# Order of VectorE's step in a three-pass attention and expert kernel: the probabilities' remainder first, the softmax scale folded into W_Q and b_Q, one negated maximum

## Chip, cores and metric

One core of a Trainium2 chip. The metric is device time in microseconds of one launch of the whole kernel, median over runs. The engines are TensorE (PE), VectorE (DVE), ScalarE (ACT), GpSimd (POOL) and SyncE (SP, which issues the DMAs).

## What is computed

A block with adaptive layer norm, causal attention and a mixture of eight low-rank experts, in float32, for 2 sequences of 1024 tokens of width 256, with 16 heads of width 128. Cut to what matters:

```python
h = layernorm(x) * (1 + ca) + sa
q, k, v = (einsum("bpd,hde->bphe", h, W) + b for W, b in ((W_Q, b_Q), (W_K, b_K), (W_V, b_V)))
scores = einsum("bqhe,bkhe->bhqk", q, k) / sqrt(128)
attn = softmax(where(causal, scores, -100000.0))
x = x + ga * (einsum(z = attn @ v, W_O) + b_O)
h = layernorm(x) * (1 + cb) + sb
x = x + gb * sum over the top 2 of 8 experts of (weight * h @ Wa[e] @ Wb[e])
```

## The kernel before

**Precision.** Every product of float32 matrices is made of three matmuls of rounded parts: each operand is split into a rounded high part and the remainder (`_hi`, `_lo`), and hi*hi, hi*lo and lo*hi are added up in PSUM. The probabilities are split the same way into two float16 halves (`halves`), scaled by 32768.

**Stages.** `prepare` (lines 266 to 467) makes the modulation, the statistics and the split weights of the first pair of heads. `attend` (471 to 1272) runs over 8 pairs of heads; pair 0 and pair 7 are written out, pairs 1 to 6 are a hardware loop. `experts` (from 1276) follows.

**Inside a pair.** There are four units u = 0..3, one for each (sequence, head of the pair), and in each unit eight steps q = 0..7, one for each tile of 128 queries. For causal attention tile q has q+1 blocks of 128 keys. The five engines each have their own instruction list with the same walk over (u, q), and meet through counting semaphores. Besides its tile a step has "pieces" (`PIECES_EVEN`, `PIECES_ODD`, lines 38 to 42): projections of the next unit's q and k (`proj`), values (`v`, units 1 and 3), output projections (`wo`, units 0 and 2), and the products with the values (`z`; k = 1 at step 4 is the second half of the unit before, k = 0 at step 5 the first half of this one).

The way of one tile q:
- TensorE, `score` (line 821), in step q-2: into one of two PSUM tiles `s_tiles[q % 2]`; so it waits until the exponential of tile q-2 has been taken (`exp_done`, line 822).
- VectorE, `maximum` (line 1085), in step q-2: an instruction that adds the mask to the diagonal block and also gives its maximum (`m_diag`, line 1091; the trace shows it as a custom instruction and an accumulator read), a reduce over the q blocks in front (`m_rest`, 1094), and a third one that combines both and multiplies by -SCALE (`neg_max`, 1098).
- ScalarE, `exponential` (line 981), in step q-1: exp(SCALE * s + neg_max) into `probs`, with the row sum.
- VectorE, `invert` (line 1101), in step q-1: 1 / row sum.
- GpSimd, `half_hi` (line 680), in step q-1: the rounded half of the normalized probabilities (685), then `inv_scaled` (687).
- VectorE, `half_lo` (line 1132), in step q: the remainder, from `probs` and the rounded half; it waits for both GpSimd instructions.
- SyncE, `transposed` (line 640): two DMA transposes into `pT`, which TensorE's `z` pieces read.

**VectorE's step** (line 1230) is, in order: `maximum` of tile q+2 (AHEAD = 2), `invert` of tile q+1, the remainders of the pieces (`lo_projection`, `lo_z`), in unit 2 after q = 2 the chain `bound` that sizes the next pair's values, and `half_lo` of tile q last.

**GpSimd's step** (line 726) begins, at (1,0), with splitting w_o; at (2,0) with splitting the next pair's W_V; at (3,0) with splitting its W_Q and W_K (each a copy, line 716, and a subtraction, line 718, of 128x512). Only then comes `half_hi` of tile q+1, and last the values' halves (`halve_values`, 701 and 703) or the addition of an output projection (`add_projected`, 695).

Of the kernel before, what the change touches and what calls it, by code (L numbers as in the profile page):

```python
# [5 lines left out]
P = 128  # L6
# [4 lines left out]
QT = SEQ // P  # L11
# [254 lines left out]
def prepare(nc, sb, sem, g):  # L266
# [6 lines left out]
    with ExitStack() as scope:  # L273
# [23 lines left out]
        ones_ready, wv_squared, bound_in, norm_psum = (sem(n) for n in ("ones_ready", "wv_squared", "bound_in", "first_norm_psum"))  # L297
        chain = sem("prep_chain")
# [5 lines left out]
        with nc.Block() as block:  # L304
# [16 lines left out]
            def _(pool):  # L321
# [7 lines left out]
                for half in range(2):  # L329
                    t = slice(HT * half, HT * (half + 1))  # L330
                    pool.wait_ge(var_ready, half + 1)
                    pool.tensor_tensor(rstd[:, t], var[:, t], power[:, t], ALU.pow).then_inc(guess_ready, 1)
                for kind in range(3):
# [5 lines left out]
            def _(act):  # L339
                act.wait_ge(cond_in, 16)  # L340
                nc.scalar.activation(cexp[:, :, :], condT[:, :, :], ACT.Exp, scale=-1.0).then_inc(c_exp, 1)
                for kind in range(3):
                    act.wait_ge(w_in[kind], 16)
                    nc.scalar.activation(w_qkv[0][:, kind, :, :].rearrange("p c n -> p (c n)"), raw[:, part(kind)],
                                         ACT.Copy).then_inc(whi_ready, 1)
# [55 lines left out]
            def _(dve):  # L401
# [61 lines left out]
                dve.wait_ge(bias_in, 16)  # L463
                bound_values(nc, v, link, g, norm_bank[:, 0:2 * DH], 0)
# [6 lines left out]
def attend(nc, sb, sem, g):  # L471
# [11 lines left out]
    with ExitStack() as scope:  # L483
# [3 lines left out]
        def split(name, shape):  # L487
# [17 lines left out]
        m_diag, m_rest, neg_max, row_sum, inv_sum, inv_scaled = (  # L505
            sbl(n, [P, SLOTS]) for n in ("m_diag", "m_rest", "neg_max", "row_sum", "inv_sum", "inv_scaled"))
# [10 lines left out]
                 "raw_qkv_in", "raw_o_in", "mask_zero", "mask_ready", "w_hi", "w_split",  # L517
                 "scores", "partial_max", "max_ready", "exp_done", "inv_ready", "inv_scaled",
# [106 lines left out]
        with nc.Block() as block:  # L625
# [52 lines left out]
            def _(pool):  # L678
# [47 lines left out]
                def pair(i, first, last):  # L726
                    for u, q, _, _, more in schedule(first, last):
# [4 lines left out]
                        if (u, q) == (2, 0) and not last:  # L732

                            wait_apart(pool, pool_spare, (S["raw_qkv_in"], 16 * (i + 1)), (S["v_psum"], v_to(i, 1, 3)))
                            split_weights(raw_qkv[:, 2, :], w_of(2), wsplit_to(i, 1))
                        if (u, q) == (3, 0) and not last:
                            for kind in range(2):
# [241 lines left out]
            def _(act):  # L979
                act_spare = (S["mask_ready"], [act.alloc_register(f"act_until_{n}") for n in range(2)])  # L980
                def exponential(i, u, q):
# [6 lines left out]
                                         scale=SCALE, accum_out=row_sum[:, s:s + 1]).then_inc(S["exp_done"], 1)  # L988
# [92 lines left out]
            def _(dve):  # L1081
                dve_spare = (S["mask_ready"], [dve.alloc_register(f"dve_until_{n}") for n in range(2)])
                v = nc.vector

                def maximum(i, u, q):
                    s = q % SLOTS
                    t = s_tiles[q % 2]
                    n = tiles_to(i, u, q)
                    wait_apart(dve, dve_spare, (S["scores"], n))
                    diag = t[:, q * P:(q + 1) * P]  # L1090
                    v.tensor_tensor_reduce(out=diag, in0=diag, in1=mask[:, :], scale=1.0, scalar=-3e38, op0=ALU.add,  # L1091
                                           op1=ALU.max, accum_out=m_diag[:, s:s + 1]).then_inc(S["partial_max"], 1)
                    if q:
                        v.tensor_reduce(out=m_rest[:, s:s + 1], in_=t[:, 0:q * P], axis=AX.X,  # L1094
                                        op=ALU.max).then_inc(S["partial_max"], 1)
                    wait(dve, S["partial_max"], (2 * QT - 1) * UNITS * i + (2 * QT - 1) * u + 2 * q + 1)
                    other = m_rest if q else m_diag
                    v.tensor_scalar(neg_max[:, s:s + 1], m_diag[:, s:s + 1], other[:, s:s + 1], -SCALE,  # L1098
                                    ALU.max, ALU.mult).then_inc(S["max_ready"], 1)
# [130 lines left out]
                def pair(i, first, last):  # L1230
                    for u, q, pieces, ahead, more in schedule(first, last):
                        if ahead:
                            maximum(*after(i, u, q, AHEAD))
                        if more:
                            invert(*after(i, u, q, 1))
# [7 lines left out]
                        half_lo(i, u, q)  # L1243
# [484 lines left out]
```

## Time and profile before

| | us |
|---|---|
| median of 3 runs | 1035.24 |
| lowest and highest | 1029.88 and 1036.47 |
| the profiled execution | 1034.97 |
| its span, first to last instruction | 1033.2 |

| engine | busy us | share of the span |
|---|---|---|
| TensorE, matmuls | 936.6 | 91% |
| TensorE, weight loads | 739.0 | 72% |
| VectorE | 809.6 | 78% |
| GpSimd | 658.8 | 64% |
| ScalarE | 481.6 | 47% |

How to read it: weight loads overlap matmuls, and the matmuls' ends are modelled, so they overlap each other a little. TensorE's mean granted clock over the span is 0.974 of full speed. A wait is listed as "engine line waited for <- who released it", and idle time of an engine that nobody waits for costs nothing. "issue" is time in which an engine waited for nothing that the profile shows.

### The profile page before, as it was taken

The page shows a single profiled execution, that of the slowest core. Times are in us where ns is not written, and L with a number is a line of the kernel's source. Part 1 is how long each engine was busy: PE and PEld are TensorE (multiplying, and loading weights), DVE is VectorE, ACT ScalarE, POOL GpSimd, SP SyncE. Part 2 cuts the span into 40 slices and gives each one's busy share as a digit, 9 for nine tenths or more (in the row PEclk, how much of TensorE's full clock was granted, in tenths as well). Part 3 has the DMA queues.
Part 4 walks back from the last instruction along what each step waited for, and adds up shares of the span by engine and source line. Part 5 has one row for each costly group of instructions (what it writes and reads, how often), then busy time and mean ns, then how long its engine had stood idle before and what let it go on. Part 6 is the DMA issues. An engine that isn't in the chain of part 4 may idle for free. (4 is left out here: it accounts for less than half of the span.)

```text
span 1033.2 us, 20161 instructions
## 1 busy us (share of the span) xinstructions
PE 936.6 (91%) x5441; PEld 739.0 (72%) x5441; DVE 809.6 (78%) x2114; ACT 481.6 (47%) x953; POOL 658.8 (64%) x851
## 2 busy tenths in 40 slices
PE   5889898989999999999999999999999995888997
PEld 5677676767777677777777777777777674667886
DVE  7588786887788778877887788778879978677666
ACT  2465454544554455445554454445544443233432
POOL 2468675766676767676767676767676776244534
PEclk9899999999999999999999999999999997798999
DMA  5255455555544454445544554455445572420001
GB/s 174 58 89 96 89 132 89 95 91 97 127 93 90 91 129 96 89 87 128 101 84 87 128 101 85 89 128 99 87 86 102 133 134 55 77 72 1 22 21 41
DMA packets 322102, 94.80 MB, mean 92 GB/s; under 512 B 312433, under 2 KB 318705, under 8 KB 321905
## 3 DMA queue, kind: packets, MB, share of 16 engines
q1 hardware_dynamic: 322032, 94.08, 44.1%
q14 instruction: 51, 0.41, 0.1%
q8 instruction: 19, 0.31, 0.1%
HBM read 16.42 MB, written 2.10 MB: 18 GB/s over the span
## 5 line engine op out<-in xcount | busy, mean ns | idle before, releaser
L685 POOL TENSOR_SCALAR halves<-probs,inv_sum 128x128 f16<-128x128 f32 (+7 forms) x256 | 222.8, 870 | 256.2 <-issue 171.4
L1137 DVE SCALAR_TENSOR_TENSOR halves<-probs,inv_scaled,halves 128x128 f16<-128x128 f32 (+7 forms) x256 | 264.5, 1033 | 45.3 <-POOL inv_scaled L687 45.0
L987 ACT ACTIVATE probs<-s_tile,neg_max 128x128 f32<-128x128 f32 (+7 forms) x256 | 188.9, 738 | 200.1 <-DVE neg_max L1098 199.3
L1094 DVE TENSOR_REDUCE m_rest<-s_tile 128x1 f32<-128x128 f32 (+6 forms) x224 | 153.1, 684 | 0.0
L814 PE MATMUL s_tile<-k_hi,q_hi 128*128 128x512 f32 (+3 forms) x384 | 139.5, 363 | 13.7 <-ACT probs L987 13.2
L814 PE MATMUL z_bank<-pT,v_hi 128*128 128x512 f16 (+3 forms) x384 | 127.2, 331 | 23.1 <-DMA pT<-halves 22.0
L815 PE MATMUL s_tile<-k_lo,q_hi 128*128 128x512 f32 (+3 forms) x384 | 134.2, 349 | 0.0
L816 PE MATMUL s_tile<-k_hi,q_lo 128*128 128x512 f32 (+3 forms) x384 | 133.5, 348 | 0.0
L815 PE MATMUL z_bank<-pT,v_hi 128*128 128x512 f16 (+3 forms) x384 | 126.7, 330 | 0.0
L816 PE MATMUL z_bank<-pT,v_lo 128*128 128x512 f16 (+3 forms) x384 | 123.3, 330 | 0.0
L814 PE MATMUL p_bank<-h_hi,w_qkv_hi 128*128 128x512 f32 x256 | 104.2, 407 | 15.0 <-POOL w_qkv_lo L718 10.0
L1091 DVE CUSTOM_DVE_ANT_0 s_tile<-s_tile,mask 128x128 f32<-128x128 f32 x256 | 74.6, 291 | 53.9 <-PE s_tile L816 52.5
L815 PE MATMUL p_bank<-h_lo,w_qkv_hi 128*128 128x512 f32 x256 | 101.5, 397 | 0.0
L816 PE MATMUL p_bank<-h_hi,w_qkv_lo 128*128 128x512 f32 x256 | 100.9, 394 | 0.0
L814 PEld LDWEIGHTS s_tile<-k_hi,q_hi 128*128 128x128 f32 x384 | 73.6, 192 | 31.5 <-ACT probs L987 21.8
L695 POOL TENSOR_TENSOR acc<-acc,projected 128x512 f32<-128x512 f32 x60 | 92.8, 1546 | 0.0
L814 PEld LDWEIGHTS z_bank<-pT,v_hi 128*128 128x128 f16 x384 | 37.8, 98 | 67.5 <-issue 40.4
L814 PE MATMUL p_bank<-w_o_hi,z_hi 128*128 128x256 f32 x256 | 77.5, 303 | 9.1 <-DVE z_lo L1145 4.7
L687 POOL TENSOR_SCALAR inv_scaled<-inv_sum 128x1 f32<-128x1 f32 x256 | 84.9, 332 | 0.0
L703 POOL TENSOR_TENSOR v_lo<-x_first,v_hi 128x512 f16<-128x512 f32 x64 | 78.1, 1220 | 5.5
L815 PEld LDWEIGHTS s_tile<-k_lo,q_hi 128*128 128x128 f32 x384 | 73.9, 193 | 8.5
L816 PEld LDWEIGHTS s_tile<-k_hi,q_lo 128*128 128x128 f32 x384 | 73.4, 191 | 8.5
(228 smaller groups left out, 2264.2 us busy)
## 6 DMA issues: line engine op xcount, KB each, us to landing
pT<-halves SPq DMA_TRANSPOSE x512, 2.6
raw<-in_wqkv SPq DMA_DIRECT2D x7, 768.0 KB, 4.9
raw<-in_wo SPq DMA_DIRECT2D x8, 256.0 KB, 2.9
out<-acc SPq DMA_DIRECT2D x3, 512.0 KB, 3.0
acc<-in_x SPq DMA_DIRECT2D x2, 512.0 KB, 4.9
wm<-in_wmod SPq DMA_DIRECT2D x1, 1024.0 KB, 9.0
acc<-in_x SPq DMA_DIRECT2D x1, 1024.0 KB, 11.2
raw<-in_wa SPq DMA_DIRECT2D x1, 1024.0 KB, 5.3
```

The costliest lines, as they stand in the source:

```text
L685: pool.tensor_scalar(halves[s][:, 0, 0:q + 1, :], probs[s][:, 0:(q + 1) * P].rearrange("p (k n) -> p k n", n=P), inv_sum[:, s:s + 1], P_SC ...
L687: pool.tensor_scalar(inv_scaled[:, s:s + 1], inv_sum[:, s:s + 1], P_SCALE, None, ALU.mult).then_inc(S["inv_scaled"], 1)
L695: pool.tensor_tensor(dst, dst, projected[k % 2][:, :], ALU.add).then_inc(S["wo_added"], 1)
L703: pool.tensor_tensor(lo, v_out[k % 2], hi, ALU.subtract).then_inc(S["v_lo"], 1)
L814: mm(dst, a[0], b[0], start=start, stop=False)
L815: mm(dst, a[0], b[1], start=False, stop=False)
L816: return mm(dst, a[1], b[0], start=False, stop=stop)
L987: nc.scalar.activation(probs[s][:, 0:w], s_tiles[q % 2][:, 0:w], ACT.Exp, bias=neg_max[:, s:s + 1], scale=SCALE, accum_out=row_sum[:, s:s ...
L1091: v.tensor_tensor_reduce(out=diag, in0=diag, in1=mask[:, :], scale=1.0, scalar=-3e38, op0=ALU.add, op1=ALU.max, accum_out=m_diag[:, s:s + ...
L1094: v.tensor_reduce(out=m_rest[:, s:s + 1], in_=t[:, 0:q * P], axis=AX.X, op=ALU.max).then_inc(S["partial_max"], 1)
L1137: v.scalar_tensor_tensor(out=halves[s][:, 1, 0:q + 1, :], in0=probs[s][:, 0:(q + 1) * P].rearrange("p (k n) -> p k n", n=P), scalar=inv_sc ...
```

## The change

VectorE's step becomes: `half_lo` of tile q, the masking of tile q+2, `invert` of tile q+1, `maximum` of tile q+2, and then the pieces. The mask is added by a plain two-input addition, and one reduce over all q+1 blocks gives the negated maximum. SCALE moves out of the softmax: GpSimd multiplies the raw W_Q of each pair by it (in `prepare` ahead of the first split, in the loop at (2,0) behind the split of W_V), VectorE multiplies b_Q once, and ScalarE's exponential has no scale.

```diff
@@ prepare, gpsimd, behind the two powers @@
+                pool.wait_ge(w_in[0], 16)
+                pool.tensor_scalar(raw[:, part(0)], raw[:, part(0)], SCALE, 1.0, ALU.mult, ALU.mult).then_inc(wq_scaled, 1)
@@ prepare, scalar, loop over kinds @@
                     act.wait_ge(w_in[kind], 16)
+                    if kind == 0:
+                        act.wait_ge(wq_scaled, 1)
@@ prepare, vector @@
                 dve.wait_ge(bias_in, 16)
+                v.tensor_scalar(biases[:, 0, :], biases[:, 0, :], SCALE, None, ALU.mult)
@@ attend, gpsimd, pair @@
                             split_weights(raw_qkv[:, 2, :], w_of(2), wsplit_to(i, 1))
+                            pool.tensor_scalar(raw_qkv[:, 0, :], raw_qkv[:, 0, :], SCALE, 1.0, ALU.mult, ALU.mult).then_inc(S["wq_scaled_in"], 1)
                         if (u, q) == (3, 0) and not last:
+                            wait(pool, S["wq_scaled_in"], i + 1)
@@ attend, scalar, exponential @@
                     nc.scalar.activation(probs[s][:, 0:w], s_tiles[q % 2][:, 0:w], ACT.Exp, bias=neg_max[:, s:s + 1],
-                                         scale=SCALE, accum_out=row_sum[:, s:s + 1]).then_inc(S["exp_done"], 1)
+                                         accum_out=row_sum[:, s:s + 1]).then_inc(S["exp_done"], 1)
@@ attend, vector @@
+                def mask_diagonal(i, u, q):
+                    wait_apart(dve, dve_spare, (S["scores"], tiles_to(i, u, q)))
+                    diag = s_tiles[q % 2][:, q * P:(q + 1) * P]
+                    v.tensor_tensor(diag, diag, mask[:, :], ALU.add).then_inc(S["masked"], 1)
+
                 def maximum(i, u, q):
                     s = q % SLOTS
-                    t = s_tiles[q % 2]
-                    n = tiles_to(i, u, q)
-                    wait_apart(dve, dve_spare, (S["scores"], n))
-                    diag = t[:, q * P:(q + 1) * P]
-                    v.tensor_tensor_reduce(out=diag, in0=diag, in1=mask[:, :], scale=1.0, scalar=-3e38, op0=ALU.add,
-                                           op1=ALU.max, accum_out=m_diag[:, s:s + 1]).then_inc(S["partial_max"], 1)
-                    if q:
-                        v.tensor_reduce(out=m_rest[:, s:s + 1], in_=t[:, 0:q * P], axis=AX.X,
-                                        op=ALU.max).then_inc(S["partial_max"], 1)
-                    wait(dve, S["partial_max"], (2 * QT - 1) * UNITS * i + (2 * QT - 1) * u + 2 * q + 1)
-                    other = m_rest if q else m_diag
-                    v.tensor_scalar(neg_max[:, s:s + 1], m_diag[:, s:s + 1], other[:, s:s + 1], -SCALE,
-                                    ALU.max, ALU.mult).then_inc(S["max_ready"], 1)
+                    wait(dve, S["masked"], tiles_to(i, u, q))
+                    v.tensor_reduce(out=neg_max[:, s:s + 1], in_=s_tiles[q % 2][:, 0:(q + 1) * P], axis=AX.X,
+                                    op=ALU.max, negate=True).then_inc(S["max_ready"], 1)
@@ attend, vector, pair @@
                     for u, q, pieces, ahead, more in schedule(first, last):
+                        half_lo(i, u, q)
+                        if ahead:
+                            mask_diagonal(*after(i, u, q, AHEAD))
+                        if more:
+                            invert(*after(i, u, q, 1))
                         if ahead:
                             maximum(*after(i, u, q, AHEAD))
-                        if more:
-                            invert(*after(i, u, q, 1))
...
                         if not last and (u, q) == NORMS_AT:
                             bound(i)
-                        half_lo(i, u, q)
@@ attend, vector, the first AHEAD tiles @@
                 for q in range(AHEAD):
+                    mask_diagonal(0, 0, q)
                     maximum(0, 0, q)
```

## Rows read from the trace of the kernel before

**Rows 1.** The page's busy times: engine, busy us (share of the span), instructions.

```profile
PE 936.6 (91%) x5441; PEld 739.0 (72%) x5441; DVE 809.6 (78%) x2114; ACT 481.6 (47%) x953; POOL 658.8 (64%) x851
```

**Rows 2.** Waits, whole span: total us, times, longest us (PEld is TensorE's weight load).

```profile
DVE halves L1137 <- POOL inv_scaled L687: 45.0, 22, 3.4
PE z_bank L814 <- DMA pT<-halves: 22.0, 14, 3.2
PEld s_tile L814 <- ACT probs L987: 21.8, 27, 3.4
PE p_bank L814 <- POOL w_qkv_lo L718: 10.0, 7, 1.5
```

**Rows 3.** Busy time of one loop pair's stretch, then TensorE's clock, DMA share, GB/s.

```profile
core 0: us, PE busy (x) PEld busy (x) DVE busy (x) ACT busy (x) POOL busy (x), PEclk, DMA share, GB/s
411.70:516.50 104.80, 99.24 (x585) 76.73 (x584) 84.11 (x221) 52.14 (x106) 73.04 (x98) 1.00 0.50 101
```

**Rows 4.** Groups by line and shape, whole span: count, busy us, mean ns, idle before.

```profile
L1091 DVE CUSTOM_DVE_ANT_0 s_tile<-s_tile,mask 128x128 f32<-128x128 f32 x256 | 74.6, 291 | 53.9 <-PE s_tile L816 52.5
...
L1098 DVE TENSOR_SCALAR neg_max<-m_diag,m_rest 128x1 f32<-128x1 f32 x224 | 48.0, 214 | 7.9
...
L1094 DVE TENSOR_REDUCE m_rest<-s_tile 128x1 f32<-128x896 f32 x32 | 34.7, 1085 | 0.0
...
L1094 DVE TENSOR_REDUCE m_rest<-s_tile 128x1 f32<-128x512 f32 x32 | 21.8, 682 | 0.0
```

**Rows 5.** Timeline of VectorE, units 2 and 3, q = 1: start us, duration us, [idle before].

```profile
411.45 0.29 DVE L1091 CUSTOM_DVE_ANT_0 s_tile<-s_tile,mask 128x128 f32<-128x128 f32 x1
...
412.24 0.21 DVE L1098 TENSOR_SCALAR neg_max<-m_diag,m_rest 128x1 f32<-128x1 f32 x1
...
414.11 0.73 DVE L1137 SCALAR_TENSOR_TENSOR halves<-probs,inv_scaled,halves 128x256 f16<-128x256 f32 x1 [1.59 <-POOL inv_scaled L687]
...
442.19 1.43 DVE L1137 SCALAR_TENSOR_TENSOR halves<-probs,inv_scaled,halves 128x256 f16<-128x256 f32 x1 [3.28 <-POOL inv_scaled L687]
```

**Rows 6.** Timeline of GpSimd: unit 2 of the pair, then unit 1 of the next.

```profile
408.47 1.66 POOL L701 CAST v_hi<-x_first 128x512 f16<-128x512 f32 x1
...
411.32 0.67 POOL L716 CAST w_qkv_hi<-raw 128x512 fp32r<-128x512 f32 x1
...
413.80 0.21 POOL L687 TENSOR_SCALAR inv_scaled<-inv_sum 128x1 f32<-128x1 f32 x1
...
492.98 0.21 POOL L687 TENSOR_SCALAR inv_scaled<-inv_sum 128x1 f32<-128x1 f32 x1
```

**Rows 7.** Timeline: exponential of tile 3 (unit 2), TensorE's score(5) in units 2, 3, 1.

```profile
413.63 0.68 ACT L987 ACTIVATE probs<-s_tile,neg_max 128x512 f32<-128x512 f32 x1
...
414.91 0.40 PE L814 MATMUL s_tile<-k_hi,q_hi 128*128 128x512 f32 x1
...
442.99 0.39 PE L814 MATMUL s_tile<-k_hi,q_hi 128*128 128x512 f32 x1
...
494.33 0.40 PE L814 MATMUL s_tile<-k_hi,q_hi 128*128 128x512 f32 x1
```

**Rows 8.** Timeline, unit 2: end of `bound`, TensorE's score(7), z piece 0, output projection.

```profile
418.68 1.29 DVE L263 TENSOR_SCALAR biases<-biases,v_scale  x1 [0.18 <-DVE v_scale L261]
...
422.90 0.50 PE L814 MATMUL s_tile<-k_hi,q_hi 128*128 128x512 f32 x1
...
426.22 0.38 PE L814 MATMUL z_bank<-pT,v_hi 128*128 128x512 f16 x1 [1.67 <-DMA pT<-halves]
...
428.18 0.34 PE L814 MATMUL p_bank<-w_o_hi,z_hi 128*128 128x256 f32 x1
```

**Rows 9.** Timeline of `prepare`: ScalarE, GpSimd, TensorE, and VectorE's last instruction.

```profile
11.12 0.61 ACT L346 ACTIVATE squares<-raw 128x512 fp32r<-128x512 f32 x1
...
13.29 1.02 POOL L332 TENSOR_TENSOR rstd<-var,power 128x4 f32<-128x4 f32 x1 [5.42 <-DVE var L433]
...
16.67 5.38 PE L396 MATMUL z_bank<-wm,cwide 128*128 128x256 f32 x16
...
25.80 0.15 DVE L414 COPY mod<-p_bank 128x4 f32<-128x4 f32 x1
```

More of the change, by code:

```diff
@@ L297, in prepare @@
         ones_ready, wv_squared, bound_in, norm_psum = (sem(n) for n in ("ones_ready", "wv_squared", "bound_in", "first_norm_psum"))
+        wq_scaled = sem("wq_scaled")
         chain = sem("prep_chain")
@@ L504, in attend @@
         mask = sbl("mask", [P, P])
-        m_diag, m_rest, neg_max, row_sum, inv_sum, inv_scaled = (
-            sbl(n, [P, SLOTS]) for n in ("m_diag", "m_rest", "neg_max", "row_sum", "inv_sum", "inv_scaled"))
+        neg_max, row_sum, inv_sum, inv_scaled = (
+            sbl(n, [P, SLOTS]) for n in ("neg_max", "row_sum", "inv_sum", "inv_scaled"))
         x_first, xn_first = g["x_first"], g["xn_first"]
@@ L516, in attend @@
                  "gates_ready", "weighed", "res_ready", "var2_ready", "guess2", "xn2_ready", "h2_T", "h2_full", "h2_lo", "squared",
-                 "raw_qkv_in", "raw_o_in", "mask_zero", "mask_ready", "w_hi", "w_split",
-                 "scores", "partial_max", "max_ready", "exp_done", "inv_ready", "inv_scaled",
+                 "raw_qkv_in", "raw_o_in", "mask_zero", "mask_ready", "w_hi", "w_split", "wq_scaled_in",
+                 "scores", "masked", "max_ready", "exp_done", "inv_ready", "inv_scaled",
                  "half_hi", "half_lo", "wv_squares", "norm_psum", "v_bound", "bound_chain", "z_psum", "z_hi", "z_lo",
```

## Prediction

> **What bounds the kernel now.** I read the page first, then the waits, one stretch of the steady loop, and the timelines of single steps. TensorE is busy for 936.6 us of a span of 1033.2 [rows 1], and over one pair of heads for 99.24 of 104.80 us at full clock [rows 3]. So TensorE's own order of work sets the time, and the other engines count only where they make it wait. The reader is to see in the waits how little there is to win: 22.0 us for transposed probabilities, 21.8 us for exponentials, 10.0 us for split weights, and VectorE's own 45.0 us for GpSimd, which today costs TensorE nearly nothing [rows 2]. A change pays if it shortens the first of these, and costs if it turns the last into a wait of TensorE. In what follows a step q is one tile of queries; u is the unit (batch, head), of which a pair has four.
>
> **What the edits cost in themselves.** Each tile loses the tail `m_diag`, `m_rest` and `neg_max`: the last is 214 ns, 256 times. The reduce takes one block of 128 more: from 682 ns at 512 columns to 1085 ns at 896 [rows 4] is 134 ns a block. The masked addition reads the same two tiles as the custom instruction's 291 ns and is not in this trace; I bound it between 0.15 us and that 0.29 us and take 0.29, the same operands. From the start of the masking to the negated maximum I get 0.29 + 0.05 + 0.68 = 1.02 us for tile 3, against 1.00 us before (the masking started at 411.45 and `neg_max` ended at 412.45) [rows 5]. So as a latency the new form is a draw, and the 55 us of `neg_max` come back as 256 blocks of 134 ns (34 us) and a lost overlap. ScalarE's `scale` costs nothing in either form. The Trainium skill, VectorE: DVE Perf Modes, section Rules for kernel authors, asks to minimize the number of instructions. By that rule alone the change is a gain; VectorE waits 45.0 us for GpSimd [rows 2] and does not set the time, so a shorter instruction list would by itself move nothing here.
>
> Scaling W_Q is a new GpSimd instruction on 128x512 f32 in each pair but the last, at (2,0), ahead of `half_hi(1)`. The trace has a cast of that size at 0.67 us [rows 6]; an elementwise one with two inputs is the upper bound, 1.43 us at most by the length of the held instruction in [rows 5]. I take 0.7 us. b_Q costs one small instruction.
>
> In the prologue the scale stands in GpSimd's queue behind the second power, which ends at 13.29 + 1.02 = 14.31 us, so it ends near 15.0. ScalarE's first weight cast, which waits for it, starts now at about 9.3 (`squares` starts at 11.12 and takes 0.61, with three casts of that length ahead of it), so 5.7 us later. Queued behind on ScalarE are two casts and `squares`, on TensorE the norms and the modulation. Their last matmul ends at 16.67 + 5.38 = 22.05 now; shifted by 5.7, less a DMA wait of half a microsecond, it ends at 27.2, and the gates' copy at 27.8. The block ends with VectorE at 25.95 now [rows 9]. I take +2 us; the ends are 0 and 5.7.
>
> **The moved remainder.** Before, VectorE's step q was: maximum(q+2), invert(q+1), pieces, half_lo(q). Now half_lo(q) stands first. It waits for GpSimd's half_hi(q), and behind it are queued the masking and maximum of tile q+2, hence ScalarE's exponential, hence TensorE's score(q+4), which needs exp(q+2) because there are two score tiles. At q = 1 GpSimd is late in three units of four, since a weight split stands at (u,0) ahead of its half_hi(1). In unit 2 the split starts at 411.32 and inv_scaled(1) ends at 414.01 [rows 6]. VectorE had masked tile 3 at 411.45 and then waited 1.59 us at half_lo(1), harmlessly; in unit 3 it waited 3.28 us [rows 5]. After the change tile 3 is behind that wait.
>
> The steps for unit 2. GpSimd's chain gets longer by the scale (+0.7) and shorter because half_lo(7) no longer runs beside its `v_hi`, which took 1.66 us where a cast of its size takes 0.67 [rows 6]: 1.0 us off, less 0.3 for half_lo(0), which takes that place. Net zero, so half_lo(1) starts at 414.05. Add 0.73 (half_lo) [rows 5], 1.02 (mask and maximum), 0.05 to ScalarE, 0.78 (exp: 0.68 and the accumulator's tail) and 0.03: the exponential is there at 416.65. TensorE wanted score(5) at 414.91 [rows 7]. It stalls **1.7 us**.
> Unit 1: release at 493.19 [rows 6] - 0.7 = 492.5, plus a half_lo(1) of 1.43 us (it meets the addition of `projected`, as in unit 3's row), plus 1.9: 495.8. Score(5) was at 494.33 [rows 7]: **1.5 us**.
> Unit 3: release at 442.1, just ahead of half_lo(1) at 442.19 [rows 5], less 0.7: 441.4, plus 3.3: 444.7. Score(5) was at 442.99, but TensorE's wait for the split weights (1.5 us at the longest [rows 2]) shrinks by the same 0.7; net **1.7 us**.
>
> The Trainium skill, SBUF - State Buffer, section Who interferes with whom, says that a VectorE instruction with two SBUF inputs and a GpSimd instruction that reads SBUF exclude each other, and that the later one waits in full. That is how I read the 1.66 and the 1.43 us [rows 5, 6]. Without such exclusion the 0.7 us of relief would be gone and half_lo(1) would be short in units 1 and 3; the two nearly cancel, and the sum would stand within 3 us of mine.
>
> Unit 2 has more behind it. Before, VectorE had maxima 3 and 4 done when it entered `bound` (which ended at 419.97) [rows 8]; half_lo(2) and half_lo(3) came after, and TensorE waited 1.67 us for their transposes. Now half_lo(2) is early, but `bound` begins later: half_lo(2) at 416.7, maximum(4) done at 418.4 (0.2 us more of stall), q_lo 0.7, `bound` 3.4: 422.6. Then half_lo(3) 0.9, maximum(5) 1.3, exp(5) 0.9 give 425.7 for score(7), which TensorE (at 422.90 + 1.9) wants at 424.8: 0.95 us. The transposes are now in time: the 1.67 us are won. half_lo(5) waits for its half_hi, and z_lo of the second half falls to 431.5, while the out-projection that needs it stood at 428.18 [rows 8] and is now at 428.18 + 1.2: 2.1 us of wait. Unit 2: 1.7 + 0.2 + 0.95 - 1.67 + 2.15 = **3.3 us**.
>
> Two small terms I carry as estimates, worked out in the same way over the steps around them: q_lo at step 7 is 0.3 us later, since half_lo(7), the masking and a one-block longer maximum now stand ahead of it, and TensorE needs its bank at once: 4 x 0.3 = 1.2. At the loop's turn half_lo(7) is no longer in front of maximum(2): -0.4.
>
> **Sum.** A pair: 1.5 + 3.3 + 1.7 + 1.2 - 0.4 = 7.3 us; seven pairs 51. The last pair has the split of w_o only: 1.5 + 0.9 = 2.4. Prologue 2. Together 55.5 us. The profiled execution had 1035.0 us about its span of 1033.2, and the median of the runs is 1035.24, so the two are the same to 0.3 us: 1035 + 55.5 = **1090.5 us**, 5.4% slower.
>
> **The rivals.**
> 1. *The residue ahead pays, faster.* If the two-tile cushion covers q = 1, what stays is the 1.67 us of transposes and the 0.4 us at the turn, seven times, against 2 us of prologue: 1035 - 14.5 + 2 = 1022.5 us. For it: the 22.0 us of [rows 2]. Against it: from exp(3) ending at 414.40 to score(5) at 414.91 there is half a microsecond of slack [rows 7], and the masking moves from 411.45 to 414.8. It decides if maximum(3) is less than 0.5 us later than exp(3) needs. Chance 0.13.
> 2. *No change.* GpSimd comes free much sooner (half_hi(1) starts 1.5 to 2 us earlier since VectorE stands idle and leaves it alone); the stalls of units 1 and 2 vanish, unit 3 keeps 1.7 minus the won transposes. 1035 + 7 x (1.7 - 1.67) + 2 = 1037 us. Against it: the casts and subtractions of the split are near their free length already (0.67 us [rows 6]). Chance 0.13.
> 3. *Only the first stalls.* VectorE catches up inside each unit (it has some 20 us of idle time in a pair [rows 3]), and only units 1 to 3 pay at score(5), with half_lo(1) at its free 0.5 us: 0.6 + 1.7 + 0.8 = 3.1 a pair, 22 in seven, and 2: 1059 us. Chance 0.24.
> 4. *My forecast*, 1075 to 1110 us: chance 0.42. Past it, where the late z_lo spreads or the scale takes 1.4 us (+0.7 in each of seven pairs for each stall it reaches, up to +15): 1105 to 1120, chance 0.08.
> That the change does not do what it says is not a case: the wait of half_lo is written ahead of the masking.
>
> **How the numbers follow.** A measurement of this kernel tells about 1% from no change. Faster 0.13 (rival 1), same 0.13 (rival 2), slower 0.74 (0.24 + 0.42 + 0.08). The range starts at 1030, inside rival 2's spread, and ends at 1112; it leaves out rival 1 and the far end, about 0.2. My forecast's own range is 1075 to 1110.
>
> **What would show it.** In the profile after: VectorE waiting for GpSimd's inv_scaled well over 45 us, nearly all ahead of the masking of tile 3 or 4; TensorE waiting for exponentials at score(5) of units 1 to 3 (1.5 to 2 us each, some 35 us together where 21.8 and less stand now); the wait of z_bank for pT near zero; a loop pair of about 112 us; VectorE's wait for scores nearly gone. The reduce at 1024 columns should take 1.22 us. If the pair stays at 104.8 us and the wait for exponentials stays near 20, rival 1 or 2 holds and the cushion was larger than I read it. If the wait at q = 1 is there but z_lo of unit 2 costs nothing, it is rival 3.

## The result and the profile after

The changed kernel is slower: median 1056.22 us of 4 runs (1053.46 to 1059.48) against 1033.5 us of 4 runs of the kernel before on the same chip, ratio 1.0223 with an interval of 1.0169 to 1.0276. That is +22.7 us where +55.5 was forecast; the interval leaves open whether it is more than 2%. The profiled execution took 1053.52 us about a span of 1051.7.

The page of the kernel after, busy times and the groups that answer to [rows 1, 4] (out<-in by count, then busy us, mean ns of one, idle time before and its releaser):

```profile
PE 940.9 (89%) x5441; PEld 738.1 (70%) x5441; DVE 798.8 (76%) x1635; ACT 479.2 (46%) x953; POOL 577.3 (55%) x859
...
L1140 DVE SCALAR_TENSOR_TENSOR halves<-probs,inv_scaled,halves 128x128 f16<-128x128 f32 (+7 forms) x256 | 266.6, 1041 | 122.1 <-POOL inv_scaled L693 106.1
...
L1101 DVE TENSOR_REDUCE neg_max<-s_tile 128x1 f32<-128x128 f32 (+7 forms) x256 | 193.9, 757 | 0.4
...
L1096 DVE TENSOR_TENSOR s_tile<-s_tile,mask 128x128 f32<-128x128 f32 x256 | 74.1, 290 | 23.6 <-PE s_tile L824 23.5
```

VectorE issues 479 instructions fewer and is 10.8 us less busy; TensorE has the same work and a longer span. GpSimd is the surprise: 577.3 us, 81.5 less than in [rows 1], although it got eight scalings more.

The waits of the kernel after (total us, times, longest us):

```profile
DVE halves L1140 <- POOL inv_scaled L693: 106.1, 118, 3.8
...
PEld s_tile L822 <- ACT probs L995: 66.3, 48, 3.5
...
PE s_tile L822 <- ACT probs L995: 49.5, 45, 3.1
...
PE p_bank L822 <- DVE z_lo L1148: 12.0, 16, 1.9
```

Read against [rows 2]: VectorE waits 106.1 us for GpSimd where it waited 45.0; the weight loads wait 66.3 us for exponentials instead of 21.8. The 22.0 us for transposed probabilities and the 10.0 us for split weights are gone. The 22.0 us were not spread evenly: seven waits of 1.3 to 1.7 us stood in unit 2 of pairs 0 to 6 (11.3 us together), and the other 10.7 us elsewhere, 3.24 in unit 0 of pair 1 and 6.2 in the last pair. Two of them, TensorE's timeline of the kernel before:

```profile
164.02 0.58 PE L814 MATMUL z_bank<-pT,v_hi 128*128 128x512 f16 x1 [3.24 <-DMA pT<-halves]
...
845.73 0.38 PE L814 MATMUL z_bank<-pT,v_hi 128*128 128x512 f16 x1 [1.84 <-DMA pT<-halves]
```

One pair of the kernel before, from `squares` of ScalarE in unit 2 to the same instruction of the next pair (columns as in [rows 3], the last but two is the granted clock):

```profile
413.11:517.46 104.35, 98.79 (x581) 76.28 (x580) 83.68 (x218) 52.12 (x106) 72.67 (x97) 1.00 0.49 101
```

Two pairs of the kernel after, cut at the same instruction; then 3 us behind the same long idle gap of TensorE (2.27 us) in each of the two, and 2.5 us behind a short one (0.91 us):

```profile
313.23:421.62 108.39, 99.43 (x581) 76.09 (x580) 82.45 (x158) 51.90 (x107) 62.23 (x98) 1.00 0.50 97
421.62:531.57 109.95, 100.99 (x581) 77.37 (x580) 82.47 (x158) 51.91 (x106) 62.24 (x98) 0.98 0.49 96
...
345.55:348.55 3.00, 2.99 (x14) 2.48 (x15) 2.74 (x6) 1.51 (x4) 2.87 (x5) 1.00 0.33 66
...
453.90:456.90 3.00, 2.97 (x9) 2.50 (x10) 2.75 (x6) 1.44 (x3) 2.85 (x5) 0.50 0.33 66
...
424.50:427.00 2.50, 2.50 (x12) 1.95 (x12) 2.44 (x4) 0.52 (x1) 1.65 (x2) 1.00 0.30 62
```

Six such stretches, from pair 0 to pair 6, took 652.3 us, 108.72 each on average; before it was 104.85. They are not alike. The first took 107.22 us against 106.96, since the kernel before stood 3.24 us for transposes in it. The other five took 104.35 to 104.60 us before; after, three took 108.39 to 108.48 at the full clock, and two 109.75 and 109.95, because TensorE's clock fell in them behind the gap of 2.27 us. So a pair costs 4.0 us more at the full clock and 5.4 to 5.6 where the clock falls. Over the six, TensorE's busy time rose from 98.92 to 100.13 us a pair; the rest of the +3.87 is idle.

6 x 3.87 = 23.2 us. Up to the first `squares`, in unit 2 of the first pair, the kernel after lost 0.4 us. From the last one on it was 5.1 us shorter: 2.1 up to the first matmul of the experts (911.7 before, 933.2 after), and 3.0 in the experts, which the change doesn't touch and whose granted clock was 0.97 against 0.95. 23.2 + 0.4 - 5.1 = 18.5 is the difference of the two spans.

Where the idle time of a pair lies, TensorE's timeline of the kernel after (start, length, [idle before <- releaser]); the first three are in unit 2, the next three in unit 3, the last two in units 0 and 1 of the next pair:

```profile
424.49 0.50 PE L822 MATMUL s_tile<-k_hi,q_hi 128*128 128x512 f32 x1 [0.91 <-ACT probs L995]
...
428.17 0.50 PE L822 MATMUL s_tile<-k_hi,q_hi 128*128 128x512 f32 x1 [0.99 <-ACT probs L995]
...
438.03 0.36 PE L822 MATMUL p_bank<-w_o_hi,z_hi 128*128 128x256 f32 x1 [0.70 <-DVE z_lo L1148]
...
453.93 0.80 PE L822 MATMUL s_tile<-k_hi,q_hi 128*128 128x512 f32 x1 [2.27 <-ACT probs L995]
454.52 0.63 PE L823 MATMUL s_tile<-k_lo,q_hi 128*128 128x512 f32 x1
454.95 0.63 PE L824 MATMUL s_tile<-k_hi,q_lo 128*128 128x512 f32 x1
...
478.96 0.50 PE L822 MATMUL s_tile<-k_hi,q_hi 128*128 128x512 f32 x1 [1.03 <-ACT probs L995]
...
508.39 0.50 PE L822 MATMUL s_tile<-k_hi,q_hi 128*128 128x512 f32 x1 [0.55 <-ACT probs L995]
```

And what released them, VectorE's timeline of the kernel after (an ordinary step of unit 1, then steps 1 to 3 of unit 2, then step 1 of unit 3):

```profile
404.90 0.15 DVE L1107 RECIPROCAL inv_sum<-row_sum 128x1 f32<-128x1 f32 x1
405.03 1.09 DVE L1101 TENSOR_REDUCE neg_max<-s_tile 128x1 f32<-128x896 f32 x1
406.40 1.02 DVE L1140 SCALAR_TENSOR_TENSOR halves<-probs,inv_scaled,halves 128x768 f16<-128x768 f32 x1 [0.28 <-POOL inv_scaled L693]
...
421.96 0.73 DVE L1140 SCALAR_TENSOR_TENSOR halves<-probs,inv_scaled,halves 128x256 f16<-128x256 f32 x1 [3.71 <-POOL inv_scaled L693]
422.61 0.29 DVE L1096 TENSOR_TENSOR s_tile<-s_tile,mask 128x128 f32<-128x128 f32 x1
422.81 0.15 DVE L1107 RECIPROCAL inv_sum<-row_sum 128x1 f32<-128x1 f32 x1
422.94 0.69 DVE L1101 TENSOR_REDUCE neg_max<-s_tile 128x1 f32<-128x512 f32 x1
424.56 1.57 DVE L1140 SCALAR_TENSOR_TENSOR halves<-probs,inv_scaled,halves 128x384 f16<-128x384 f32 x1 [0.94 <-POOL inv_scaled L693]
...
428.22 0.46 DVE L256 SCALAR_TENSOR_TENSOR size_of<-size_of,h_bound 128x1 f32<-128x1 f32 x1
...
429.46 0.23 DVE L263 TENSOR_SCALAR biases<-biases,v_scale  x1 [0.18 <-DVE v_scale L261]
...
450.71 1.42 DVE L1140 SCALAR_TENSOR_TENSOR halves<-probs,inv_scaled,halves 128x256 f16<-128x256 f32 x1 [3.71 <-POOL inv_scaled L693]
452.05 0.29 DVE L1096 TENSOR_TENSOR s_tile<-s_tile,mask 128x128 f32<-128x128 f32 x1
```

The chain is the forecast one. In unit 2 VectorE stands 3.71 us at half_lo(1), then masks tile 3; ScalarE takes its exponential at 423.66, and score(5) starts at 424.49, 0.91 us after TensorE wanted it. In unit 3 the same wait is followed by a half_lo(1) of 1.42 us, the exponential starts at 453.10, and score(5) is 2.27 us late; the matmuls behind it run at the lower clock in this pair.

GpSimd ahead of that release in unit 2, timeline of the kernel after:

```profile
416.58 0.61 POOL L707 CAST v_hi<-x_first 128x512 f16<-128x512 f32 x1
...
420.49 0.62 POOL L742 TENSOR_SCALAR raw<-raw 128x512 f32<-128x512 f32 x1
421.20 0.48 POOL L691 TENSOR_SCALAR halves<-probs,inv_sum 128x256 f16<-128x256 f32 x1
421.64 0.21 POOL L693 TENSOR_SCALAR inv_scaled<-inv_sum 128x1 f32<-128x1 f32 x1
...
424.43 1.28 POOL L701 TENSOR_TENSOR acc<-acc,projected 128x512 f32<-128x512 f32 x1
```

`v_hi` takes 0.61 us where it took 1.66 beside half_lo(7) [rows 6]. VectorE's half_lo(2), which starts 0.13 us after GpSimd's addition at 424.43, is stretched to 1.57 us; the same form takes 0.62 us in e12 (at 415.19). That agrees with the Trainium skill, SBUF - State Buffer, section Who interferes with whom, by which the later one of such a pair waits for the earlier one.

### The profile page after: what moved, and what is told of

The parts are those of the page before. It is cut to its first block and busy times, and to the rows that moved or that the text cites. A ratio compares the mean times of both kernels' runs of the same rounds, so it can differ in the third digit from the quotient of the medians.

```text
span 1051.7 us, 19496 instructions
## 1 busy us (share of the span) xinstructions
PE 940.9 (89%) x5441; PEld 738.1 (70%) x5441; DVE 798.8 (76%) x1635; ACT 479.2 (46%) x953; POOL 577.3 (55%) x859
## 5 line engine op out<-in xcount | busy, mean ns | idle before, releaser
L691 POOL TENSOR_SCALAR halves<-probs,inv_sum 128x128 f16<-128x128 f32 (+7 forms) x256 | 190.5, 744 | 361.7 <-issue 258.0
L1140 DVE SCALAR_TENSOR_TENSOR halves<-probs,inv_scaled,halves 128x128 f16<-128x128 f32 (+7 forms) x256 | 266.6, 1041 | 122.1 <-POOL inv_scaled L693 106.1
L1101 DVE TENSOR_REDUCE neg_max<-s_tile 128x1 f32<-128x128 f32 (+7 forms) x256 | 193.9, 757 | 0.4
L822 PE MATMUL s_tile<-k_hi,q_hi 128*128 128x512 f32 (+3 forms) x384 | 142.3, 371 | 49.6 <-ACT probs L995 49.5
L822 PEld LDWEIGHTS s_tile<-k_hi,q_hi 128*128 128x128 f32 x384 | 74.2, 193 | 75.7 <-ACT probs L995 66.3
L1096 DVE TENSOR_TENSOR s_tile<-s_tile,mask 128x128 f32<-128x128 f32 x256 | 74.1, 290 | 23.6 <-PE s_tile L824 23.5
L709 POOL TENSOR_TENSOR v_lo<-x_first,v_hi 128x512 f16<-128x512 f32 x64 | 82.7, 1292 | 5.5
L822 PE MATMUL p_bank<-w_qkv_hi,h_hi 128*128 128x256 f32 x256 | 76.2, 298 | 5.8 <-DVE q_lo L1125 4.2
L1125 DVE SCALAR_TENSOR_TENSOR k_lo<-p_bank,biases,k_hi 128x512 fp32r<-128x512 f32 x64 | 47.7, 746 | 40.2 <-ACT k_hi L1004 40.2
L701 POOL TENSOR_TENSOR acc<-acc,projected 128x512 f32<-128x512 f32 x60 | 76.9, 1282 | 0.0
```

The costliest lines, as they stand in the source:

```text
L691: pool.tensor_scalar(halves[s][:, 0, 0:q + 1, :], probs[s][:, 0:(q + 1) * P].rearrange("p (k n) -> p k n", n=P), inv_sum[:, s:s + 1], P_SC ...
L701: pool.tensor_tensor(dst, dst, projected[k % 2][:, :], ALU.add).then_inc(S["wo_added"], 1)
L709: pool.tensor_tensor(lo, v_out[k % 2], hi, ALU.subtract).then_inc(S["v_lo"], 1)
L822: mm(dst, a[0], b[0], start=start, stop=False)
L1096: v.tensor_tensor(diag, diag, mask[:, :], ALU.add).then_inc(S["masked"], 1)
L1101: v.tensor_reduce(out=neg_max[:, s:s + 1], in_=s_tiles[q % 2][:, 0:(q + 1) * P], axis=AX.X, op=ALU.max, negate=True).then_inc(S["max_ready ...
```

## The experiments

Medians beside 1032.5 to 1033.5 us of the kernel before on the same chips. TensorE's idle gaps over 0.15 us in one pair come to 5.5 us before and 8.96 after; "pair" is the mean of the six stretches (104.85 and 108.7).

| run | start and edit | us | ratio to before, interval | pair, us |
|---|---|---|---|---|
| e1 | before, remainder first | 1144.29 | 1.1085 [1.1053, 1.1117] | 119.3 |
| e2 | after, old order | 1044.05 | 1.0102 [1.0076, 1.0128] | 106.4 |
| e3 | after, splits at step 4 | 1059.06 | 1.0250 [1.0224, 1.0276] | 108.2 |
| e4 | after, half_lo(1) last | 1049.41 | 1.0155 [1.0125, 1.0186] | 108.3 |
| e5 | after, invert behind maximum | 1152.39 | 1.1169 [1.1146, 1.1193] | 120.8 |
| e6 | after, no scaling | 1056.01 | 1.0231 [1.0207, 1.0254] | 108.7 |
| e7 | before, remainder, invert, maximum | 1050.82 | 1.0198 [1.0175, 1.0220] | 107.75 |
| e8 | before, half_lo(2) ahead of `bound` | 1033.23 | 1.0006 [0.9990, 1.0023] | 104.8 |
| e9 | after, small splits | 1021.05 | 0.9884 [0.9857, 0.9911] | 103.83 |
| e10 | before, small splits | 1010.90 | 0.9792 [0.9771, 0.9813] | 101.97 |
| e11 | before, half_lo(3) ahead of the pieces | 1031.61 | 0.9983 [0.9964, 1.0002] | 104.8 |
| e12 | before, invert ahead of maximum | 1025.30 | 0.9928 [0.9907, 0.9950] | 103.7 |

### Order or instructions: e1 and e2

```diff
@@ e1, from before @@
                     for u, q, pieces, ahead, more in schedule(first, last):
+                        half_lo(i, u, q)
...
-                        half_lo(i, u, q)
```

> The kernel before with one edit: half_lo(q) stands first in VectorE's step; masking, maximum, scale as before. Theory A (the order alone makes the loss: the wait of half_lo(1) for GpSimd's weight splits now stands ahead of the maximum of tile 3): about +17 us against before, 1045 to 1056, a loop pair of 107 to 109 us, waits of TensorE for exponentials well above those of before. Theory B (the new instructions make the loss): within 5 us of before. In both, GpSimd's busy time falls by about 80 us, if it was half_lo beside its own instructions that lengthened them.

```diff
@@ e2, from after @@
-                        half_lo(i, u, q)
                         if ahead:
                             mask_diagonal(*after(i, u, q, AHEAD))
+                            maximum(*after(i, u, q, AHEAD))
                         if more:
                             invert(*after(i, u, q, 1))
-                        if ahead:
-                            maximum(*after(i, u, q, AHEAD))
...
+                        half_lo(i, u, q)
```

> The changed kernel with half_lo(q) put back last in VectorE's step (and maximum ahead of invert): only the plain masking, the single negated maximum, and SCALE in W_Q and b_Q remain. Theory A: 1033 to 1040 us, that is the prologue's 2 us and nothing or little more; GpSimd's busy time stays near 660 us. Theory B: 1050 us or more.

e1 lost 111 us, five times what the whole change loses, and no theory had expected it. e2, which keeps the new instructions and the scaling, is 1.0% slower than the kernel before, between the two theories' ranges, although it issues fewer VectorE instructions and has the old order. Its GpSimd is busy 664.0 us, e1's 574.9: moving half_lo, not the new forms, takes GpSimd's load off. The two parts do not add up (e1 and e2 together cost far more than the change does), so something in the change must protect it from e1's loss.

### Is it the split weights: e3 and e4

```diff
@@ e3, from after, gpsimd (and in the last pair a load that waits for the split, three steps later) @@
-                        if (u, q) == (1, 0):
+                        if (u, q) == (1, 4):
...
-                        if (u, q) == (2, 0) and not last:
+                        if (u, q) == (2, 4) and not last:
@@ e4, from after, vector @@
-                        half_lo(i, u, q)
+                        if not (q == 1):
+                            half_lo(i, u, q)
...
+                        if q == 1:
+                            half_lo(i, u, q)
```

> The changed kernel with GpSimd's splits of w_o and of W_V (with the scaling of W_Q) moved from step 0 of units 1 and 2 to step 4, where GpSimd has idle time; SyncE's load of Wa in the last pair goes from (1,2) to (1,5) so that it does not hold up the transposes. Unit 3 keeps its split at step 0. Theory A: the stalls of TensorE at the scores of units 1 and 2 go (2.4 us a pair in the trace of the change), unit 3's 2.3 us stays: 1037 to 1043 us. Theory B: no change against 1056.

> The changed kernel with half_lo(q) last in the step at q = 1 alone, first at all other q. Theory A: the wait for GpSimd at q = 1 stands behind maximum(3) again, so at least 3 us a pair come back: 1030 to 1040 us, and it may be under before, since the remainders of q = 2 and 3 stay ahead. Theory B: no change against 1056.

e3 took the stalls at score(5) out of units 1 and 2, as the mechanism says, and gained nothing in time, where 13 to 19 us were expected. The wait for z_lo grew from 0.70 to 1.96 us, so the idle gaps of a pair fell only from 8.96 to 7.76 us. And TensorE's matmuls ran slower (the granted clock of all six executions was 0.957 to 0.961, against 0.973 to 0.977). In the profiled one it was busy for 604.9 us over the six pairs against 600.8, and for 267.1 against 261.2 us behind them, at 0.92 against 0.95. e4 gained 0.6% (the two intervals overlap a little), also less than expected. TensorE's timeline of e4, units 2 and 3:

```profile
424.68 0.50 PE L822 MATMUL s_tile<-k_hi,q_hi 128*128 128x512 f32 x1 [2.15 <-ACT probs L995]
...
453.75 0.50 PE L822 MATMUL s_tile<-k_hi,q_hi 128*128 128x512 f32 x1 [1.70 <-ACT probs L995]
```

These are at score(6): freed at tile 3, the wait stands in front of tile 4, as half_lo(2) is now queued behind half_lo(1). Unit 1's stall went. So a late GpSimd is a real cause of the stalls at score(5), but moving it or stepping aside at one step mostly moves the stall.

### What protects the change: e5 and e7

```diff
@@ e5, from after @@
                         if ahead:
                             mask_diagonal(*after(i, u, q, AHEAD))
+                            maximum(*after(i, u, q, AHEAD))
                         if more:
                             invert(*after(i, u, q, 1))
-                        if ahead:
-                            maximum(*after(i, u, q, AHEAD))
@@ e7, from before @@
-                        if ahead:
-                            maximum(*after(i, u, q, AHEAD))
+                        half_lo(i, u, q)
                         if more:
                             invert(*after(i, u, q, 1))
+                        if ahead:
+                            maximum(*after(i, u, q, AHEAD))
...
-                        half_lo(i, u, q)
```

> The changed kernel with one edit: invert(q+1) goes behind maximum(q+2) instead of between its masking and its reduce. Theory C (with the remainder first, GpSimd has only the stretch from invert(q+1) to the next half_lo to make its half; each reduce put in front of invert takes 0.3 to 1.2 us from it in every step): near the order-only kernel, 1120 to 1145 us, VectorE's waits for inv_scaled far above 106 us. Theory D (the order-only kernel was slow for its old instructions, the accumulator reads and the third instruction): 1056 to 1065 us.

> The kernel before with the order half_lo(q), invert(q+1), maximum(q+2), pieces; masking, maximum, scale as before, so nothing of the new instructions. Theory C: 1045 to 1060 us, close to the change, since GpSimd is released ahead of the maximum; 85 us of the order-only kernel's loss come back. Theory D: 1120 us or more.

e5 loses what e1 loses (a little more than theory C allowed), e7 what the change loses. In each of the two comparisons, e1 with e7 and e5 with the change, only the place of `invert` differs. Waits of e5:

```profile
DVE halves L1140 <- POOL inv_scaled L693: 206.8, 208, 3.7
...
PE p_bank L822 <- DVE z_lo L1148: 41.2, 17, 3.0
```

and VectorE's timeline of e5 in ordinary steps of unit 2:

```profile
478.83 1.09 DVE L1101 TENSOR_REDUCE neg_max<-s_tile 128x1 f32<-128x896 f32 x1
479.83 0.15 DVE L1107 RECIPROCAL inv_sum<-row_sum 128x1 f32<-128x1 f32 x1
481.33 1.02 DVE L1140 SCALAR_TENSOR_TENSOR halves<-probs,inv_scaled,halves 128x768 f16<-128x768 f32 x1 [1.34 <-POOL inv_scaled L693]
```

VectorE's half_lo(q+1) needs GpSimd's half_hi(q+1), which needs VectorE's invert(q+1). With the remainder at the head of the step and invert at the end of the one before, nothing lies between the two: VectorE waits for GpSimd's whole step, 1.34 us here; 208 such waits add up to 206.8 us. In the change the reduce, 1.09 us at 896 columns, lies between them and covers it, and the same half_lo waited 0.28 us (the rows at 404.90 to 406.40 above). In the kernel before the maximum and the pieces of the next step lay between them.

### The scale: e6

```diff
@@ e6, from after: prepare and attend, gpsimd @@
-                pool.tensor_scalar(raw[:, part(0)], raw[:, part(0)], SCALE, 1.0, ALU.mult, ALU.mult).then_inc(wq_scaled, 1)
...
-                            pool.tensor_scalar(raw_qkv[:, 0, :], raw_qkv[:, 0, :], SCALE, 1.0, ALU.mult, ALU.mult).then_inc(S["wq_scaled_in"], 1)
```

> The changed kernel without the scaling of W_Q, in the prologue and in the loop (b_Q is still scaled; the softmax is taken of unscaled scores, which is the part left out). Expected 1056 less 2 us for the prologue, and 0.6 us a pair in unit 2's stall, less than 4 us: 1048 to 1054. If it falls under 1045, the scale cost more than its own 0.62 us a pair.

1056.01 against 1056.22 us: the median shows no cost of the scale, where 2 to 8 us were expected. The trace shows one. In e6 score(5) of unit 2 is not late at all (0.91 us in the change), and the idle gaps of a pair are 7.96 us instead of 8.96. But TensorE's clock fell in every pair of e6's profiled execution, and only in two of the last five in the change's:

```profile
422.03:531.14 109.11, 101.06 (x581) 77.42 (x580) 82.48 (x159) 51.96 (x107) 61.76 (x96) 0.98 0.50 97
```

Against the change's pairs at the same clock of 0.98 (109.75 and 109.95) a pair of e6 is 0.5 to 0.8 us shorter. The granted clock of all five executions of e6 (0.963 to 0.969) is below that of the four of the change (0.973 to 0.977). So the scale costs about 0.9 us of idle time a pair, and slower matmuls took the gain back.

### The won transposes: e8 and e11

```diff
@@ e8, from before @@
+                        half_lo(i, u, q)
                         if not last and (u, q) == NORMS_AT:
                             bound(i)
-                        half_lo(i, u, q)
@@ e11, from before, ahead of the pieces @@
+                        if q == 3:
+                            half_lo(i, u, q)
...
-                        half_lo(i, u, q)
+                        if q != 3:
+                            half_lo(i, u, q)
```

> The kernel before with half_lo(2) of unit 2 ahead of the chain `bound` instead of behind it, nothing else. The change won TensorE's wait for transposes (22 us in the whole trace of before). If half_lo(2) standing behind bound was its cause: 1.2 to 1.7 us a pair, 1021 to 1027 us. If it is half_lo(3), which still stands behind bound, that is late: no change, 1031 to 1035.

> The kernel before with half_lo(3) ahead of the pieces of step 3 instead of behind them, nothing else. Moving half_lo(2) ahead of bound won nothing; if half_lo(3) is what TensorE's 1.67 us in unit 2 waits for, it comes 0.7 us earlier and a pair gains 0.7 us: 1026 to 1029 us. If neither, 1031 to 1035.

Neither moved the time or the wait (1.68 and 1.66 us a pair). Having half_lo(2) done ahead of `bound`, or half_lo(3) ahead of its pieces, is not enough. The same wait is 1.18 us in e12 and 0.47 in e10 (both below), where VectorE waits less for GpSimd (14.2 and 9.3 us instead of 45.0), so GpSimd seems to have a part in it. Which instruction of step 3, behind `bound`, would have to go first was not tried, and why the change wins this wait wholly is argued and not shown.

### How much is GpSimd: e9 and e10

```diff
@@ e9 and e10, split_weights, from the second pair on @@
+                    if not whole[0]:
+                        raw, hi, lo = (t[:, 0:8] for t in (raw, hi, lo))
```

> The changed kernel in which, from the second pair on, GpSimd's weight splits do 8 of 512 columns (left out: the rest of the split, so the products of later pairs use stale weights); everything else runs as before. To be read against its twin, the kernel before with the same cut. Theory A (the loss is GpSimd's lateness behind the splits, standing ahead of the maximum): the stalls at score(5) of units 1 to 3 and the late z_lo go, and the two kernels differ by no more than the prologue, 6 us at most: 1020 to 1035. Rival E (the remainder first costs in every step, splits or not): 15 us or more above its twin.

> The kernel before with the same cut of GpSimd's splits (left out: columns 8 to 511 of each split from the second pair on). Both theories: only TensorE's wait for the split weights goes, 1.4 us a pair, about 10 us: 1020 to 1027.

With the splits all but gone, the kernels before and after differ by 1021.05 - 1010.90 = 10.2 us instead of 22.7. So some 12.5 us of the loss comes with the split weights, net of the 10.0 us that TensorE waits for them in the kernel before alone, and 10 us is there without them. That lies between the two expectations (6 us at most, 15 or more): neither theory holds alone. In the last five stretches e9 takes 103.23 to 103.38 us and e10 100.87 to 101.23. Waits of e10, the kernel before with small splits:

```profile
PEld s_tile L819 <- ACT probs L992: 16.4, 13, 3.4
PE z_bank L819 <- DMA pT<-halves: 14.8, 14, 3.2
...
DVE halves L1142 <- POOL inv_scaled L687: 9.3, 15, 3.4
```

VectorE's wait for GpSimd falls from 45.0 to 9.3 us here; in e9 it is still 67.9 us, for the remainder stands right behind GpSimd's half in every step.

### A faster version: e12

```diff
@@ e12, from before @@
-                        if ahead:
-                            maximum(*after(i, u, q, AHEAD))
                         if more:
                             invert(*after(i, u, q, 1))
+                        if ahead:
+                            maximum(*after(i, u, q, AHEAD))
```

> The kernel before with invert(q+1) ahead of maximum(q+2), half_lo last as before. Theory C says that invert's place matters only where the next half_lo follows at once: here within 5 us of before, 1028 to 1037. If invert's place were worth something by itself, 1000 to 1020.

The half of the reordering that e7 and e5 showed to be good, alone and with half_lo last, beats both kernels: 1025.30 us, 0.7% under before and 2.9% under after. Neither expectation held: the gain of 7.8 us is larger than the 5 us that theory C allowed, and short of 13. Waits of e12:

```profile
PE z_bank L814 <- DMA pT<-halves: 16.9, 13, 2.7
DVE halves L1137 <- POOL inv_scaled L687: 14.2, 14, 1.6
...
PE p_bank L814 <- POOL w_qkv_lo L718: 5.2, 7, 0.8
```

GpSimd gets its reciprocal earlier by the length of a maximum, so everything behind half_hi comes earlier: all three waits are shorter than in [rows 2] (22.0, 45.0, 10.0). GpSimd's busy time fell too, from 658.8 to 616.5 us, since its instructions now meet others of VectorE. How much of the gain is the earlier start, and how much the shorter instructions, was not separated.

## Why the prediction came out as it did

**Right.** The direction, and the mechanism at the head of the chain. TensorE's order sets the time, and the wait of half_lo(1) for GpSimd became a wait of TensorE for exponentials: 106.1 us of waiting, TensorE 0.91, 0.55 and 2.27 us late at score(5) of units 2, 1 and 3. The wait for transposed probabilities went, as said. The reduce at 1024 columns takes 1.22 us, the masked addition 0.29, the scaling 0.62 (0.7 forecast); the first projection starts 2.5 us later (2 forecast). The wide range from 1030 to 1112 us held, the forecast's own range from 1075 to 1110 did not. Rival 3 (only the first stalls, 3.1 us a pair, 1059 us, chance 0.24) came nearest, in part by luck: the stalls at score(5), net of the split weights, make 2.3 us a pair, and the rest comes from steps that it left out.

**Wrong: the size.** Three steps of the sum failed: the terms of unit 2 behind `bound`, the terms at the end and the turn of a unit, and the wins outside unit 2, which had no term. The sum had 7.3 us a pair; 3.87 were measured on average, 4.0 in a pair at the full clock. Term by term:

| term of the sum, us a pair | forecast | measured |
|---|---|---|
| unit 1, score(5) | 1.5 | 0.55 |
| unit 2, first stalls | 1.7 + 0.2 | 0.91 + 0.99 |
| unit 2, score(7) behind `bound` | 0.95 | 0 |
| unit 2, z_lo of the second half | 2.15 | 0.70 |
| unit 2, transposes won | -1.67 | -1.67 |
| unit 3, net of the split weights | 1.7 | 2.27 - 1.42 = 0.85 |
| q_lo ends, four units | 1.2 | 0.3 |
| turn of the loop, unit 0 | -0.4 | +0.84 |

The measured terms add up to 3.5; they are alike in the last five stretches. In a pair at the full clock TensorE was also busy 0.6 us longer (99.43 against 98.79), which makes 4.1, against 4.0 by its length. Where the clock fell another 1.5 us came on top, for which the sum had no term.

1. *"`bound` 3.4"* was carried over from one row as the length of the chain. It took 1.92 us (427.77 to 429.69; L256 0.46 and L263 0.23 where they were 0.90 and 1.29): GpSimd's addition now met L256 only at its end, and L263 not at all. With it the 0.95 us at score(7) became 0 and the 2.15 us at z_lo became 0.70: 2.4 us a pair, the largest miss inside a pair.
2. *"1.0 us off, less 0.3 for half_lo(0)"*, the relief of GpSimd, was mis-sized. From the start of half_hi(0) to the end of inv_scaled(1) GpSimd took 5.47, 6.03 and 7.35 us in units 1 to 3 before and 4.41, 5.75 and 6.33 after, with 0.62 of scaling in unit 2: about 1.0 us less each, not 0.7. And half_hi(0) begins 0.6 us earlier, counted back from the time at which TensorE wants score(5); invert now runs ahead of the maximum, a place that I had counted as nothing. In unit 2 the two first stalls came out at 1.9 us as forecast, but by luck: score(5) was late by 0.8 us less, and score(6) by 0.8 more, as half_lo(2) took 1.57 us beside GpSimd's addition.
3. *Unit 3*: the stall at score(5) was 2.27 us, where my steps give 2.4. The wait for split weights was to shrink by 0.7 of 1.5 and vanished, mostly because TensorE, held up in unit 2, came to it 1.3 us later: 25.2 us after it wanted score(5) of unit 2 before, 26.4 after, with the split done at 26.5 and 26.4.
4. *q_lo at step 7, 4 x 0.3*: 0.3 in all. *The turn*, -0.4: unit 0 has stalls of 1.03 and 0.73 us for exponentials (0.92 once before), although no split stands in it. This is a part of the 10 us that e9 and e10 show without splits, and it had no term in my sum.
5. *"The transposes are now in time: the 1.67 us are won"*, seven times, is 11.7 us; all 22.0 went. The waits outside unit 2, in the first two pairs and the last one, had no term. That is a part of why the pair that I took seven times cost next to nothing at the start: 0.4 us up to unit 2 of the first pair and 0.3 in the stretch behind it, and why the end of attention came out 2.1 us shorter, where I had 2.4 us more for the last pair alone. In the two profiled executions (18.5 us apart, 55.5 forecast) the six stretches account for 20.6 us of the miss of 37, and the rest of the kernel for the other 16.4, of which 3.0 stand in the experts.

What I had not seen at all is the loop half_hi, half_lo, invert. My working gave the place of invert no term at all; with invert behind the maximum the same change costs 11.7% (e5), beyond my range. And *"as a latency the new form is a draw"* does not hold for the whole kernel: e2 has the forms (and the scale) without the order and loses 1.0%, with 28.8 us of waiting for transposes and 28.2 us of weight loads waiting for exponentials, 6.8 and 6.4 us more than in [rows 2]. Waits for transposes of 0.89 to 2.15 us stand in unit 0 of four of the last five stretches, where the kernel before has 0.25 us or less; what makes them late was not followed. With the order fixed, the forms add little: e7 to the change is 1.0198 to 1.0223, with overlapping intervals.

## What to carry to other kernels

Before an instruction is moved to the head of a step, look for a round trip through another engine: what it waits for may itself wait for something at the tail of the step before, and then the whole latency of the other engine is paid in every step. Put what starts the other engine first and what needs its answer last, with the independent work between; starting it earlier alone was worth 0.7% here. And when a stall is removed on one engine, take the lengths of what runs beside it from the new neighbours: three instructions here lost about half of their length or more (1.66 to 0.61, 1.29 to 0.23, 0.90 to 0.46 us) once the other engine was elsewhere.

## What the runs showed of the hardware

- GpSimd's busy time fell from 658.8 us to between 572 and 584 us in every run with the remainder first and whole splits (e1 574.9, e5 579.8, e7 572.3, e3 583.5), and stayed at 664.0 in e2. So VectorE's remainder where it stood before costs GpSimd some 80 us in this kernel. Half of that came without moving it: e12 has it last, and GpSimd is busy for 616.5 us.
- The same gap need not have the same price. In each of the six stretches of the kernel after TensorE stood 2.2 to 2.3 us at score(5) of unit 3. In three of them its granted clock was 0.50 or 0.51 for the next 3 us, the lower of its two levels (1.2 of 2.4 GHz), and its 128x512 matmuls took 0.63 us where the same ones took 0.40 in unit 2. In the three others it stayed at 1.00 (the windows from 453.90 and 345.55). Behind the gap of 0.91 us it was 1.00. The fall costs such a pair 1.5 us. When two kernels differ by 1 us a pair, as e6 and the change do, look at the clock before the medians are read.
- A kernel with more such gaps loses twice. In e1 the six stretches take 119.27 us each instead of 104.85, and TensorE is busy 103.87 us of each for the work of 98.92, at a granted clock of 0.97. Of the 14.4 us, 5.0 are matmuls that ran slower:

```profile
103.30:818.90 715.60, 623.19 (x3471) 473.80 (x3470) 513.21 (x1309) 309.98 (x632) 371.43 (x577) 0.97 0.44 89
```
